# One graph-attention layer on eight cores: pair ends, W's low parts and comparisons moved, the bias as one matmul of 33 rows, another cut of the last output tile

**Profile.** The page is one execution under the profiler, slowest core; times in us unless marked ns, Lnnn a source line. Parts: engine busy times, 40 slices in busy tenths (PEclk is TensorE's granted clock), DMA queues, the critical chain, the costliest instruction groups (busy, mean ns, idle before and its releaser), DMA issues.

```text
span 679.3 us, 18813 instructions; the slowest of 8 cores (677.3 to 679.3 us)
## 1 busy us (share of the span) xinstructions
PE 662.2 (97%) x7732; PEld 572.1 (84%) x7732; DVE 537.0 (79%) x1081; ACT 520.9 (77%) x912; POOL 73.7 (11%) x45
## 2 busy tenths in 40 slices
PE   7999999999999999999999999999899999998997
PEld 5666666666999999999998999999899999688754
DVE  6897888888898798798378999854989684689836
ACT  5564668887599989898659898971998879588714
POOL 0126545564000000000000000000000000000000
PEclk8999999999999999999999999999999999999999
DMA  8999998962344233343244445372656694000203
GB/s 247 302 309 331 280 281 268 333 224 94 125 157 110 95 110 93 112 110 100 89 124 140 124 142 145 99 240 57 167 183 215 173 215 152 1 18 25 81 22 124
DMA packets 30362, 105.57 MB, mean 155 GB/s; under 512 B 3381, under 2 KB 3893, under 8 KB 30150
## 3 DMA queue, kind: packets, MB, share of 16 engines
q1 hardware_dynamic: 30278, 104.38, 49.7%
HBM read 85.46 MB, written 18.91 MB: 154 GB/s over the span
## 4 chain that ended last, share of the span: by engine, by line
PE 81%; DVE 8%; ACT 4%; issue 3%; DMA 2%; SPq 0%; DVEq 0%; ACTq 0%
PE acc L699 28%; PE yb L617 14%; PE yb L619 14%; PE yb L618 14%; PE acc L612 2%; ACT m L835 2%; PE xT L612 2%; DVE prod L1133 1%; DVE m L1106 1%; DVE vals L1141 1%; DMA hT<-hT_by_tile 1%; DMA vals<-w_seq 1%; PE acc L682 1%; PE acc L683 1%; PE acc L684 1%
## 5 line engine op out<-in xcount | busy, mean ns | idle before, releaser
L835 ACT ACTIVATE m<-arow,bs 128x512 int8<-128x512 f32 x480 | 301.2, 709 | 7.5 <-DVE bs L1039 5.6
L699 PE MATMUL acc<-vals,m 128*128 128x130 f16 x3968 | 242.8, 220 | 2.9 <-DVE vals L1141 1.9
L699 PEld LDWEIGHTS acc<-vals,m 128*128 128x128 fp8e4 x3968 | 234.5, 98 | 5.3 <-DVE vals L1141 2.4
L617 PE MATMUL yb<-wy,hT 128*128 128x260 f16 (+1 forms) x512 | 133.6, 261 | 1.8 <-DVE bs L1039 1.7
L619 PE MATMUL yb<-wy,hT 128*128 128x260 f16 (+1 forms) x512 | 133.2, 260 | 0.0
L618 PE MATMUL yb<-wy,hT 128*128 128x260 f16 (+1 forms) x512 | 132.9, 260 | 0.0
L617 PE MATMUL yb<-wx,hT 128*128 128x195 f16 (+1 forms) x416 | 115.9, 279 | 3.3 <-DVE wx L1016 1.7
L618 PE MATMUL yb<-wx,hT 128*128 128x195 f16 (+1 forms) x416 | 115.9, 279 | 0.0
L619 PE MATMUL yb<-wx,hT 128*128 128x195 f16 (+1 forms) x416 | 115.8, 278 | 0.0
L854 ACT ACTIVATE vals<-prod 128x520 f16<-128x520 f32 x128 | 75.0, 637 | 35.4 <-DVE prod L1133 24.9
L1141 DVE SCALAR_TENSOR_TENSOR vals<-vals,prod 128x520 f16<-128x520 f16 x128 | 83.4, 694 | 6.6 <-ACT vals L854 6.6
(11 more groups left out here) (192 smaller groups left out, 899.1 us busy)
## 6 DMA issues: line engine op xcount, KB each, us to landing
hT<-hT_by_tile SPq DMA_DIRECT2D x87, 512.0 KB, 4.1
seq_y<-x SPq DMA_DIRECT2D x31, 512.0 KB, 9.5
hT_by_tile<-hT SPq DMA_DIRECT2D x20, 512.0 KB, 7.2
m<-adj SPq DMA_DIRECT2D x12, 512.0 KB, 9.6
arow<-a_by_head SPq DMA_DIRECT2D x16, 256.0 KB, 5.9
wst<-w_out SPq DMA_DIRECT2D x8, 512.0 KB, 6.5
hT_by_tile<-prod SPq DMA_DIRECT2D x6, 512.0 KB, 8.2
hT_by_tile<-hid SPq DMA_DIRECT2D x6, 512.0 KB, 6.8
```

What stands on the lines that cost most here:

```text
L617: pe.matmul(y, left[:, 0, k, :], hi[:, k, c0:c1], start=k == 0, stop=False)
L699: i = pe.matmul(acc[:, it, m * 2 * DC:(m + 1) * 2 * DC], mask[:, j, it * P:(it + 1) * P], vals[:, u % V_SLOTS, j, m, 0:2 * DC], start=b == ...
L835: i = act.activation(m1s[m1_slot(u)][:, j, :].bitcast(I8), arow[:, h % AROW_SLOTS, :], ACT.Sign, bias=bs[:, h, b * BLK + j:b * BLK + j + 1])
```

**Timings so far.**

- time, median of 3 runs: 681.81 us (680.81 to 749.44)
- profiled execution's own time: 681.12 us
- its span on the slowest core (all cores 677.3 to 679.3): 679.3 us
- TensorE (PE) busy: 662.2 us, 97%
- weight loads (PEld) busy: 572.1 us, 84%
- VectorE (DVE) busy: 537.0 us, 79%
- ScalarE (ACT) busy: 520.9 us, 77%
- GpSimd (POOL) busy: 73.7 us, 11%
- granted clock of TensorE on that core: 0.996
- PE busy in 0 to 40 us: 33.31 us
- PE busy in 345 to 385 us: 37.59 us
- PE busy in 475 to 487 us: 10.27 us
- PE busy in 590 to 625 us: 32.64 us
- PE busy in 650 to 679.3 us: 25.73 us

**Reference program.**

```python
h = jnp.maximum(_layernorm(x, axis=-1), 0.0)                  # 4096 x 1024
seq = (h @ W_seq).reshape(N, H, DH)                           # 16 heads of 64
score1 = jnp.einsum('nhd,d->hn', seq, a1)
score2 = jnp.einsum('nhd,d->hn', seq, a2)
scores = leaky_relu(score1[:, :, None] + score2[:, None, :], negative_slope=0.2)
scores = scores + (1.0 - adj)[None, :, :] * MASK_VAL
attn = jax.nn.softmax(scores, axis=-1)
hidden = jnp.einsum('hij,jhd->ihd', attn, seq).reshape(N, D_IN)
return x + jax.nn.elu(hidden @ W_out + b_out)
```

**Patch.** The loops of `finish` on VectorE run at other places: one item later for pairs that end in an item, and, for pairs owed after a chunk, not in the first items behind a join. `differences` stands ahead of `take_y` and `take_b` at a join. The low parts of `W` are made one item later. In the last chunk unit 54's comparisons are spread over three items, the first pass of the masks (now `ones`) of units 55 to 57 runs earlier than the second, and output tile 0 is multiplied in three groups instead of two. The bias is one matmul of 33 rows (high part in row 0, low part in row 32, zeros between) where it was two of one row. The last output tile is cut into 512, 384 and 128 columns, where it was 512, 256 and 256. Rows of `wy` are 264 wide, where they were 260.

```diff
 DC = DH + 1
-VROW = 136
+VROW, WROW = 136, 264
 ALPHA = 0.2
...
+BIAS_ROWS, LO_ROW = 33, 32
 EDGE = 0xC0
...
-PIECES = [(t, 0, D) for t in range(IT - 1)] + [(IT - 1, 0, BANK), (IT - 1, BANK, 3 * BANK // 2), (IT - 1, 3 * BANK // 2, D)]
+OUT_BEHIND = {UNITS - 2 * NB - 1: (0, 1), UNITS - NB - 3: (2, 3), UNITS - NB - 1: (4, 5)}
+PIECES = [(t, 0, D) for t in range(IT - 1)] + [(IT - 1, 0, BANK), (IT - 1, BANK, D - P), (IT - 1, D - P, D)]
...
 FIRST_COMPARED[3] = [T + 2] * BLK
-LATE_COMPARED = {52: 118, 55: 120, 53: 121, 56: 122, 57: 124, 54: 130, 58: 132, 59: 133, 60: 135, 61: 136, 62: 137, 63: 139}
+PARTS_COMPARED = {54: ((126, (7, 0, 1, 2, 3)), (127, (4, 5)), (128, (6,)))}
+LATE_COMPARED = {52: 118, 55: 120, 53: 121, 56: 122, 57: 124, 58: 132, 59: 133, 60: 135, 61: 136, 62: 137, 63: 139}
...
                 compared[n].append((u, j))
+        elif u in PARTS_COMPARED:
+            for n, js in PARTS_COMPARED[u]:
+                compared[n] += [(u, j) for j in js]
         else:
...
 ITEMS, AT, COMPARED, MASKED, MADE = plan()
-COMPARE_ORDER = [u for parts in COMPARED for u, j in parts if j == BLK - 1]
+FIRST_J, LAST_J = {}, {}
+for parts in COMPARED:
+    for u, j in parts:
+        FIRST_J.setdefault(u, j)
+        LAST_J[u] = j
+COMPARE_ORDER = [u for parts in COMPARED for u, j in parts if j == LAST_J[u]]
 TAIL = Q
+ONES_AHEAD = {124: 55, 126: 56, 127: 57}
+ONES_ORDER = []
+for n in range(len(ITEMS)):
+    ONES_ORDER += [u for u in MASKED[n] if u not in ONES_AHEAD.values()] + [ONES_AHEAD[m] for m in (n,) if m in ONES_AHEAD]
...
 W_AT |= {3 * T + n: (4, k) for k, n in enumerate((6, 8, 11, 14, 19, 22, 26, 29))}
-WA_AT = {n + 2: c for n, (c, k) in W_AT.items() if k == K - 1 and c < NP}
+WA_AT = {n + 3: c for n, (c, k) in W_AT.items() if k == K - 1 and c < NP}
...
         wx = sb("wx", [P, 2, K, COLS[0]], F16)
-        wy = sb("wy", [P, 2, K, COLS[1]], F16)
+        wy = sb("wy", [P, 2, K, WROW], F16)
         wst = sb("wst", [P, 2 * D])
...
         a_prod = sb("a_prod", [P, CH[0], DH])
-        ones_row = sb("ones_row", [1, P], F16)
+        ones_row = sb("ones_row", [BIAS_ROWS, P], F16)
         stats = sb("stats", [P, 2, 6])
...
         r_sb = (hT_f[:, 0:D], hT_f[:, D:2 * D], hT_f[:, 2 * D:3 * D], wy_f[:, 0:D])
-        bias = seq_y3[0:1, 0:D]
-        bias_parts = seq_y3[0:1, D:2 * D].bitcast(F16).rearrange("p (x d) -> p x d", x=2)
+        bias = seq_y3[0:BIAS_ROWS, 0:D]
+        bias_parts = seq_y3[0:BIAS_ROWS, D:3 * D // 2].bitcast(F16)
...
         o_ps = (yb[:, 0:2, :], xT[:, 0:2, :], acc[:, 0:2, :])
-        o_last = (acc[:, 2:3, :], acc[:, 3:4, 0:BANK // 2], yb[:, 0:1, 0:BANK // 2])
+        o_last = (acc[:, 2:3, :], acc[:, 3:4, 0:BANK - P], yb[:, 0:1, 0:P])
...
         shares_made, weighted, hid_made = sem("shares_made"), sem("weighted"), sem("hid_made")
-        bias_loaded, bias_hi_made, bias_made = sem("bias_loaded"), sem("bias_hi_made"), sem("bias_made")
+        bias_zeroed, bias_loaded, bias_hi_made, bias_made = sem("bias_zeroed"), sem("bias_loaded"), sem("bias_hi_made"), sem("bias_made")
         own_loaded = [sem(f"own_loaded{t}") for t in range(IT)]
...
-                    sp.wait_ge(m1_made, UNITS - NB + t + 1)
+                    sp.wait_ge(m1_made, ONES_ORDER.index(UNITS - NB + t) + 1)
                     sp.dma_start(own[t], x[t * P:(t + 1) * P, :]).then_inc(own_loaded[t], 16)
...
                     if n == 3 * T + 4:
-                        sp.wait_ge(prod_made, products_of(1))
-                        sp.dma_start(bias, b_out.rearrange("(a d) -> a d", a=1)).then_inc(bias_loaded, 16)
+                        sp.wait_ge(bias_zeroed, 1)
+                        for row in (0, LO_ROW):
+                            sp.dma_start(bias[row:row + 1, :], b_out.rearrange("(a d) -> a d", a=1)).then_inc(bias_loaded, 16)
                     c, k = W_AT.get(n - 3, (0, 0))
...
                 for c in range(1, NP):
+                    if c == NP - 1:
+                        pool.wait_ge(prod_made, products_of(1))
+                        pool.memset(bias, 0.0).then_inc(bias_zeroed, 1)
                     top_of_all(c)
...
                             pe.wait_ge(ones_row_made, 1)
-                            for x in range(2):
-                                pe.matmul(o, ones_row[:], bias_parts[:, x, cols], start=x == 0, stop=False)
+                            pe.matmul(o, ones_row[:], bias_parts[:, cols], start=True, stop=False)
                         pe.matmul(o, left[:, 0, :], w[:, 0, :], start=False, stop=False)
...
                             pe.wait_ge(b_taken, Q - T)
-                            for k in range(3):
-                                project_out(0, k)
-                        if u == UNITS - NB - 1:
-                            for k in range(3, K - 2):
+                        if u in OUT_BEHIND:
+                            for k in OUT_BEHIND[u]:
                                 project_out(0, k)
...
                     h, b = divmod(u, NB)
-                    if j == 0:
+                    if j == FIRST_J[u]:
                         if m1_before(u) is not None:
...
                                        bias=bs[:, h, b * BLK + j:b * BLK + j + 1])
-                    if j == BLK - 1:
+                    if j == LAST_J[u]:
                         i.then_inc(above, 1)
...
                     if n == 3 * T + 6:
-                        act.wait_ge(bias_loaded, 16)
-                        act.activation(bias_parts[:, 0, :], bias, ACT.Copy, scale=W_SCALE).then_inc(bias_hi_made, 1)
+                        act.wait_ge(bias_loaded, 32)
+                        act.activation(bias_parts, bias, ACT.Copy, scale=W_SCALE).then_inc(bias_hi_made, 1)
                     if q is not None and 0 < q < T:
...
-                def masks(u):
+                def ones(u):
                     b = u % NB
...
                                              ALU.bitwise_xor, ALU.bitwise_and).then_inc(m1_made, 1)
-                    dve.wait_ge(m1_made, u + 1)
+
+                def masks(u):
+                    if u not in ONES_AHEAD.values():
+                        ones(u)
+                    one = m1s[m1_slot(u)].bitcast(U32)
+                    dve.wait_ge(m1_made, ONES_ORDER.index(u) + 1)
                     if u >= M0_SLOTS:
...
                     split_lo(0, k)
-                before = ended = owed = None
+                before = ended = later = owed = None
                 for n, (q, u) in enumerate(ITEMS):
...
                         tops(n // T - 1)
+                        differences(n // T - 1)
                         if q is not None:
...
                             take_b(q)
-                        differences(n // T - 1)
                     elif n > T and n % T == 2:
...
                         masks(v)
+                    if n in ONES_AHEAD:
+                        ones(ONES_AHEAD[n])
                     if y_first:
...
                             products(v + 1)
-                    if ended is not None and ended % 2:
-                        finish(ended // 2)
-                    ended = None
-                    if owed is not None and n % T and n % T != T - 1:
+                    if later is not None:
+                        finish(later // 2)
+                    later, ended = ended if ended is not None and ended % 2 else None, None
+                    if owed is not None and 3 < n % T < T - 1 and (n % T > 6 or not MASKED[n]):
                         finish(owed)
...
                             take_a(c, t)
-                    c, k = W_AT.get(n - 1, (0, 0))
+                    c, k = W_AT.get(n - 2, (0, 0))
                     if c:
...
                         dve.wait_ge(bias_hi_made, 1)
-                        dve.scalar_tensor_tensor(bias_parts[:, 1, :], bias, W_SCALE, bias_parts[:, 0, :], ALU.mult, ALU.subtract
+                        low = slice(LO_ROW, LO_ROW + 1)
+                        dve.scalar_tensor_tensor(bias_parts[low], bias[low], W_SCALE, bias_parts[low], ALU.mult, ALU.subtract
                                                  ).then_inc(bias_made, 1)
```

**Forecast.** TensorE was taken to bound the kernel, busy 662.2 of 679.3 us. Gains of 2 + 1.8 + 1.7 + 0.3 = 5.8 us, less 0.7 given back, led from 681.4 to 676.3 us, 8 times in 10 between 674.0 and 679.5.

**Effect.** Change in run time: -0.4%.

The changed kernel took 678.52 us, median of 6 runs (677.80 to 679.34). The ratio is 0.996 with a 95% interval of 0.9946 to 0.9973, so about 2.7 us were won. The forecast was 676.3 us.

What follows compares the result with a forecast made beforehand.

Steps and rivals of the forecast that it cites:

- Joins: TensorE's three stops behind the joins, 3.3 us waiting for VectorE's evictions of projected tiles: about two thirds vanish, 2 us won.
- the return of some waiting: VectorE work is only moved, so some meets another deadline and gives back perhaps 0.7 us.
- Last chunk: Two stops for values, 2.4 us: comparisons on ScalarE and a pair end on VectorE leave the chain, 1.8 us won.
- Bias: Output projection: eight banks' worth of columns lose one matmul of about 0.22 us each, 1.7 us, all on the path.
- Last piece: End of kernel: halving the last piece shortens its two ScalarE and last VectorE instructions, about 0.3 us won.
- The slow case: Deferred pair ends and low parts delay other evictions and values, 6 us or more: 684 us; over 2% slower 0.01.

**Why the prediction was right in the direction and short on the size.**

**The gain was 2.7 us where 5.1 were forecast (681.4 to 676.3), and the main cause is the clock of TensorE behind one stop.** The change took away three stops behind the joins and made one other longer: TensorE now waits 1.95 us, where it waited 0.84, for the sums of head 6 at about 380 us. Behind that stop part of the cores run at half clock for some microseconds: a unit's 64 matmuls took 5.42 us there instead of 3.79. In the 6 runs, 18 of 48 cores had a mean clock below 0.9985; they took 676.2 us, the others 674.1, and the time is that of the slowest of eight. The slowest core was one of those in every run, 676.7 us on average; the slowest of the others was 675.0 us on average. So the clock ate an estimated 1.7 of the missing 2.4 us. Not each of the 18 owes it to the stop: of the two in the profiled run one had its fall there, and the other, the slowest core, had it at 10 to 15 us. But that early fall is rare. The kernels without a stop above 1.89 us had 10 low cores in 344, at which rate 48 cores would have one or two.

**That the length of the stop can do this, and not only the order of the work around it, was shown by lengthening it alone.** With W's low parts made one item earlier the stop was 0.83 us and 2 of 32 cores had the low clock. With scratch work on VectorE in that same kernel it was 1.89 us and 1 of 32 had it; with one scratch instruction more it was 2.28 us, 45 of 80 cores had it, and the time rose by 1.8 us against the kernel before beside each. In all kernels that were run:

| stop for the sums of head 6, us | cores with a clock below 0.9985 |
|---|---|
| 0.83 (low parts of W earlier) | 2 of 32 |
| 0.95 (pair ends back behind the join) | 0 of 32 |
| 1.57 (one low part earlier) | 2 of 24 |
| 1.89 (low parts earlier, plus three scratch instructions) | 1 of 32 |
| 1.95 (the changed kernel) | 18 of 48 |
| 1.95 (bias as two matmuls) | 28 of 72 |
| 1.94 (half of the last comparisons) | 11 of 32 |
| 2.28 (low parts earlier, plus four scratch instructions) | 45 of 80 |
| 1.95, and 2.30 in the last chunk | 32 of 48 |

The kernel before, whose longest stops in mid-kernel were 1.86 and 1.73 us, had it in 5 of 224 cores. The rows come from several chips, and each chip of the experiments had kernels of both kinds. In the profiled runs the stretch of low clock was found right behind the stop in one core of the changed kernel and in three of each of four others with a stop of 1.94 us or more; in five cores, one of the kernel before among them, it lay between 10 and 20 us. For runs without a profile only a core's mean clock is known. Why 1.89 us left the clock alone and 1.94 did not, in nearly the same place, was not tried further, so something beside the length may have a part in it. The Trainium skill, on its page "TensorE: Matmul & The Clock Gate", section "What's actually happening", says that the clock is one of two levels and follows from how busy the array has lately been. The trace fits both: the clock fell behind a stop, the stretch behind it has a mean of 0.66, as a part at half clock and the rest at full clock would give, and it is back at 1.00 in the next 5 us.

**Cores at full clock: about 3.9 us won.** In the two profiled executions they take 678.3 us before and 674.5 after. The parts, on one core, come to 3.7 us: 1.8 in stops at the joins, 0.4 lost in the last chunk, 1.7 for the bias, 0.6 at the end. From the means over all runs it reads 4.6 us (678.7 to 674.1), but those runs come from different sets. That either comes near the forecast 5.1 us is partly luck: the waits were to shrink by 3.1 us in all (2 + 1.8 - 0.7) and shrank by 1.4.

**Joins: 2 us forecast, 1.8 us measured in stops; this step was right as far as it went.** Stops of 0.80, 0.77 and 1.73 us for evictions and 0.20 and 0.84 us for sums became two of 0.55 and 1.95 us: 4.34 - 2.50 = 1.8 us. With the pair ends put back, stops of 0.41 and 1.20 us for evictions returned and the one for the sums of head 6 was 0.95 us. With the low parts of W put back, a stop of 1.33 us returned and the one for the sums was 0.83 us. So both moves together make the long stop. At the second join VectorE has no room to move work in: in the changed kernel it works without an idle stretch from 361.4 us to the eviction at 381.0 us, with the moved pair end and low parts in it. With the one low part put earlier, but still ahead of that eviction, the stop only fell to 1.57 us, and another of 0.22 us appeared. The prediction counted the return of some waiting (0.7 us), but as a sum; that several short stops gathered into one long one, and what a long one does to the clock, was not in it. This is the step that failed by what it left out.

**Last chunk: 1.8 us forecast, nothing measured; this step failed in its mechanism.** The stops there went from 2.36 us in two to 2.79 us in three. The prediction took the pair end and the comparisons for something in the way of the values, that a better order would clear. But the pair end only moved from in front of unit 58's masks to in front of unit 59's, and the stop moved with it (1.31 us). And TensorE, coming earlier and with 6 of the 18 output matmuls behind unit 59 moved ahead of unit 58, then met ScalarE: in this stretch a unit costs ScalarE 4.9 us of comparisons and 1.1 us of values, and TensorE 3.6 us. With half of the comparisons of units 60 to 63 left out, the stop before unit 61 (1.30 us) vanished, which shows that it is ScalarE's. The one before unit 59 stayed at 1.31 us while ScalarE itself waited 3.39 us for VectorE, which shows that it is VectorE's; that the pair end in VectorE's list makes it is read from the timeline, as no run left the pair end out. Measured the other way, by putting the last chunk back alone, its stops come to 3.30 us instead of 2.79: the rearrangement is worth 0.5 us there, and it keeps away a stop of 2.30 us, behind which the clock fell as well.

**Bias: 1.7 us forecast, about 1.5 us measured; right.** One matmul of 512 columns fewer in each of eight banks is 8 x 0.215 = 1.72 us. With two matmuls again the time was 680.0 us instead of 678.5 (1.0 us more by the ratios to the kernel before), the cores at full clock took 1.4 us more, and only 0.2 us vanished in the last chunk's stops. 33 rows cost what one row costs: from the bias to the next matmul it is 0.32 us with one matmul of 33 rows, and 0.54 us with two of one row, which is one of 0.215 us more.

**Last piece: 0.3 us forecast, 0.6 us measured.** From the start of the last matmul to the end of the span it was 3.84 us with 256 columns and 3.26 us with 128 on the core compared, so the step was right and its size small by half. It was not run alone.

**The slow case** (684 us) did not come. Its sum was off as well: 6 us of new waiting less the 2 us of bias and last piece gives 685.4 us from 681.4.

**What to carry to other kernels.**

When the engine that bounds a kernel waits for others, moving work between them often gathers waits instead of removing them: list every stop with its length, before and after, and not their sum alone. Where the other engine works without a gap ahead of the awaited instruction, as VectorE did here for 20 us, moving work from one place ahead of it to another ahead of it brings nothing. A single stop of the matrix engine may cost more than its length, because the clock can fall behind it: a kernel with two stops of 1.33 and 0.83 us took 677.3 us here, and one with a single stop of 1.95 us took 678.5. And since the time is that of the slowest of eight cores, an event that comes to a third of the cores comes to nearly every run: look at the clock of each core first.

**What the runs showed of the hardware that was not expected.**

The clock of TensorE fell behind stops as short as 1.94 to 2.30 us in an otherwise full timeline, in about a third to two thirds of the cores. The low cores took 1.2 to 2.1 us more than the others in the five kernels concerned (676.2 against 674.1 us in the changed kernel, 677.9 against 676.2 us with the stop of 2.28 us, 676.4 against 675.2 us with the last chunk put back). Cores that ran the same program with the same stop differed in it.

A product of two tensors on VectorE (128x256, f32) took 1.92 us in the first chunk, while GpSimd worked on a product of its own. In the kernel before the median of the eight such products was 0.43 us. From the timeline of core 6 of the kernel after:

```profile
88.99 1.86 POOL L603 TENSOR_TENSOR ex<-seq_x,a 128x768 f32<-128x768 f32 x1 [5.26 <-DVE bs L1075]
89.21 1.92 DVE L1039 TENSOR_TENSOR wst<-wst,a 128x256 f32<-128x256 f32 x1
```

Moving W's low parts by one item put eight of these products beside GpSimd's: their mean went from 701 to 1787 ns, and back to 709 ns with the low parts back. The Trainium skill, on its page "SBUF — State Buffer", section "SBUF: two separate sides", says that VectorE with two inputs in SBUF and a GpSimd instruction that reads SBUF share a pair of ports: whichever starts first holds it for its whole instruction, and the other waits. The trace agrees: GpSimd's product ends at 88.99 + 1.86 = 90.85 us, and VectorE's, started at 89.21 us, only at 91.13 us. It cost TensorE little here: on the cores at full clock up to then, its unit behind the stop at about 204 us began at 203.8 us on average in the kernel before and at 204.0 us in the kernel after.
